# Residual of layer 3 in one vector operation, input loads in a new order, every engine's list re-written

## The chip, the cores and the metric

The kernel runs on the 8 cores of one Trainium2 chip. Each core works on its own eighth of the batch and nothing is exchanged between them. The metric is the device time of the slowest core in microseconds (us); a time is the median over several executions.

## The reference, cut to what matters

64 graphs of 128 nodes with 256 features pass through four residual layers. Each layer normalises its input over the features, applies ReLU, runs a graph network on the result `h` and adds what comes out to `x`:

```
h = relu(layernorm(x));  x = x + L0(h, adj)     # attention by one softmax over the nodes of a graph
h = relu(layernorm(x));  x = x + L1(h, adj)     # q k^T scores, exp, weighted by adj
h = relu(layernorm(x));  x = x + L2(h, adj)     # tanh, leaky, exp, weighted by adj
h = relu(layernorm(x));  x = x + L3(h, adj)     # hypergraph convolution, twice
# L3: z = layer_norm(relu(conv(h, W1, b1)));  y = conv(z, W2, b2);  return y + h
```

The last line is what the change is about. Layer 3 has a residual of its own, so the output is `x + (y0 + b2) + h`, with `h` the normalised, rectified input of layer 3, `b2` a bias row and `y0` the second convolution without its bias.

## The kernel before, in words

Each core has 8 graphs, worked on as 4 pairs (`g` = 0 to 3). `XA[g]` and `XB[g]` (128 nodes x 2 graphs x 256 features, fp32) hold `x` in turn; layer 3 finds its input in `XB[g]`, and the output is built in `XA[g]`. Every layer of every pair is cut into steps (`norm3.1` is the normalisation of layer 3 for pair 1), and each engine has a list, `ORDER`, of the steps in which it runs them. An engine takes its list strictly in order; a step that waits for a semaphore holds everything behind it on that engine. The loads are issued by SyncE, one after the other on one queue, in an order written out in the code (lines 259 to 278), ahead of the waits for the stores (L281, L282).

TensorE does all products and transposes. Most products are split in three: each fp32 factor is made into a high part and a low part in fp32r, ScalarE (ACT) making the high part (`hi...`, lines L441, L580, L415) and VectorE (DVE) the low one (`lo...`, L628, L636). DVE also does the statistics (`stats`, `aggr`, `eps`, `neg`: L596 to L615), the residual additions (`x1` to `x3`: L753, L796, L826), the small softmax steps of layer 0 (`w0` L730, `wrow` L737, `prow` L744 and L746, `soft` L749), and at the end the variance of the hidden layer (`var_h`, L644 to L651), its scaling (`z`, L657) and the output (`out`, L662). GpSimd (POOL) makes `rstd` (a power, L309), the masked adjacency (`masked`, L366 and L368), parts of the weights, the bias products `bqk` (L332, L334), and sums.

The opening: SyncE's queue brings `wqk0`, `x` of pair 0 in two halves, `cols` (small columns, among them the mask), `adjT` of pair 0, `wqk1`, `wv0`, then the rest. On TensorE `m0` uses `wqk0`; `gather0.0` needs the masked adjacency, for which POOL needs `cols` and `adjT`; `vecs` and `m1` use `wqk1` (and `vecs` needs `bqk`); `project0_a.0` is the first step of the long run of split products.

The residual of layer 3, per pair, is made in three operations before the output step `out` adds the product to `xb`:

```
# ACT, scaleH: two activations, XA = H * rstd      (H = relu(x - mean); rstd follows later)
# POOL, xb:    xb = XB + b2
# POOL, xbh:   xb = xb + XA                         (waits for both)
# DVE, out:    XA = psum + xb
```

The step `z` of DVE overwrites `H[g]` and waits for `xbh.g`. Lists as they stood in the places that matter:

```
"scalar":  norm3.0 scaleR.0 tanh2.1 y2.1 exp2.1 scaleH.0 hi3.0 ... scaleR.2 scaleH.1 scaleH.2 ... square_1.3 scaleH.3
"gpsimd":  rstd2.3 xb.0 xb.1 rstd3.1 xbh.0 xb.2 ... xbh.1 xbh.2 rstd_h_b.0 rstd_h_a.0 xb.3 ... xbh.3
```

Of the kernel before, what the change touches and what calls it, by code (L numbers as in the profile page):

```python
# [21 lines left out]
ORDER = {  # L22
    "tensor": """
        m0 turn0.0 gather0.0 vecs m1 project0_a.0 turn0.1 gather0.1 project0_b.0 project0_a.1 turn_w.0
        project0_b.1 turn0.2 turn_soft.0 gather0.2 turn0.3 gather0.3 turn_w.1 project0_a.2 project0_b.2
        turn_soft.1 project0_a.3 turn_w.2 turn1.0 gram.0 project0_b.3 gram.1 turn_soft.2 mix1.0 values1a.0
        turn1.1 turn_w.3 scores1.0 values1b.0 values1a.1 mix1.1 turn_soft.3 average1.0 gram.2 turn1.2
        scores1.1 values1b.1 bw2 mix1.2 turn2.0 values1a.2 average1.1 scores1.2 values1b.2 turn1.3 hidden2.0
        gram.3 turn_s.0 average1.2 turn2.1 mix1.3 values1a.3 average2.0 scores1.3 values1b.3 turn2.2 turn_D.0
        hidden2.1 average1.3 turn_s.1 hidden2.2 gather.0 average2.1 turn_s.2 turn2.3 first_0.0 first_1.0  # L30
        turn_D.1 hidden2.3 average2.2 turn_s.3 second_b.0 turn_D.2 gather.1 second_a.0 average2.3 first_1.1
        gather.2 turn_sq.0 turn_D.3 first_0.1 first_0.2 gather.3 first_1.2 second_b.1 second_a.1 first_0.3
        turn_sq.1 first_1.3 second_a.2 turn_sq.2 scatter_a.0 scatter_b.0 second_b.2 second_a.3 turn_sq.3
        scatter_a.1 second_b.3 scatter_b.1 scatter_b.2 scatter_a.2 scatter_a.3 scatter_b.3
    """,
    "vector": """
        stats0.0 aggr0.0 eps0.0 neg0.0 has.0 lo_m0 lo0.0 stats0.1 aggr0.1 eps0.1 has.1 neg0.1 stats0.2 binv.0
        aggr0.2 eps0.2 binv.1 stats0.3 lo0.1 aggr0.3 eps0.3 neg0.2 w0_b.0 w0_a.0 lo_m1 neg0.3 wrow.0 w0_a.1
        out_vecs prow.0 wa soft.0 x1.0 w0_b.1 lo0.2 stats1.0 aggr1.0 wrow.1 eps1.0 lo0.3 prow.1 shift1.0
        w0_a.2 w0_b.2 soft.1 x1.1 stats1.1 wrow.2 aggr1.1 eps1.1 prow.2 lo1.0 w0_b.3 w0_a.3 shift1.1 soft.2  # L40
        x1.2 stats1.2 has.2 wrow.3 aggr1.2 lo1.1 prow.3 binv.2 eps1.2 has.3 p1.0 shift1.2 soft.3 x1.3 x2.0
        stats2.0 aggr2.0 lo1.2 stats1.3 neg2.0 eps2.0 aggr1.3 eps1.3 p1.1 deg.0 binv.3 shift1.3 out_bw2 lo2.0
        x2.1 stats2.1 aggr2.1 p1.2 neg2.1 eps2.1 s2.0 lo1.3 asum leaky.0 x2.2 a2.0 stats2.2 lo2.1 aggr2.2
        neg2.2 eps2.2 x3.0 stats3.0 aggr3.0 p1.3 eps3.0 neg3.0 scaleG.0 s2.1 lo2.2 x2.3 leaky.1 stats2.3
        aggr2.3 a2.1 neg2.3 s2.2 deg.1 eps2.3 lo3.0 x3.1 leaky.2 stats3.1 lo2.3 deg.2 aggr3.1 a2.2 eps3.1
        lo_h_0.0 neg3.1 scaleG.1 s2.3 lo_h_1.0 x3.2 leaky.3 stats3.2 aggr3.2 a2.3 scaleG.2 neg3.2 eps3.2 lo3.1
        deg.3 x3.3 stats3.3 aggr3.3 eps3.3 scaleG.3 neg3.3 lo3.2 var_h_a.0 lo_h_1.1 var_h_b.0 lo_h_0.1 lo3.3
        lo_h_0.2 z_a.0 z_b.0 lo_h_1.2 var_h_b.1 var_h_a.1 lo_h_0.3 z_b.1 lo_h_1.3 out_a.0 var_h_a.2 z_a.1
        out_b.0 var_h_b.2 var_h_a.3 z_b.2 out_a.1 z_a.2 var_h_b.3 out_b.1 z_a.3 z_b.3 out_b.2 out_a.2 out_a.3
        out_b.3  # L50
    """,
    "scalar": """
# [1060 lines left out]
```

## Time and profile before

| | us |
|---|---|
| median of 3 runs | 106.33 (106.16 to 106.65) |
| the profiled execution, its own time | 105.61 |
| its span on the slowest core (core 3) | 103.5 |
| spans of the 8 cores | 102.4 to 103.5 |
| TensorE busy in the span | 97.0 |
| DVE, ACT, POOL busy | 83.1, 72.5, 69.7 |

The span runs from the first to the last instruction of a core; the execution's own time has about 2.1 us around it. All times inside the trace count from the span's start. TensorE is busy for 94% of the span, so what its idle places cost and what could open new ones decides the time; the other engines' totals matter only where TensorE waits for them.

### The profile page before, as it was taken

Reading aid. Unit: us, or ns where it says so; the run is one execution under the profiler, and the core shown is the slowest. Engines: PE = TensorE matmul, PEld = TensorE weight load, DVE = VectorE, ACT = ScalarE, POOL = GpSimd, SP = SyncE. Lnnn points to the kernel's source line nnn. Section 1 sums busy time; section 2 is a strip of 40 time slices with the busy share of each in tenths; the row PEclk is TensorE's granted clock in tenths of the full one; section 3 lists DMA queues with packets and bytes.
Section 4 is the critical chain, followed back from the end, with each engine's and each line's share of the span. In section 5 each row is a group of like instructions: output and inputs, shape, how many; then the busy total and the mean of one; then the engine's idle time right before and its main releaser. Section 6 shows DMA issues by size and latency. Waiting matters only on the chain.

```text
span 103.5 us, 2262 instructions; the slowest of 8 cores (102.4 to 103.5 us)
## 1 busy us (share of the span) xinstructions
PE 97.0 (94%) x656; PEld 87.8 (85%) x656; DVE 83.1 (80%) x385; ACT 72.5 (70%) x181; POOL 69.7 (67%) x91
## 2 busy tenths in 40 slices
...
DMA packets 3583, 6.57 MB, mean 64 GB/s; under 512 B 498, under 2 KB 1778, under 8 KB 3572
## 3 DMA queue, kind: packets, MB, share of 16 engines
...
q8 instruction: 5, 0.08, 0.3%
...
HBM read 5.39 MB, written 1.05 MB: 62 GB/s over the span
## 4 chain that ended last, share of the span: by engine, by line
PE 76%; DVE 9%; DMA 8%; issue 2%; SPq 2%; DVEq 0%
PE psum L855 68%; DMA raw<-in_wqk_dram 8%; PE psum L851 7%; DVE XA L662 1%; DVE H L657 1%; DVE XA L796 1%; DVE wrow L746 1%; PE psum L989 1%; DVE stats L596 1%; DVE hT L730 0%; DVE var L648 0%; DVE hT L645 0%; DVE m_lo L672 0%; SPq L257 0%; SPq L262 0%
## 5 line engine op out<-in xcount | busy, mean ns | idle before, releaser
L309 POOL TENSOR_TENSOR rstd<-var,minus_half 128x2 f32<-128x2 f32 x16 | 11.5, 723 | 12.4 <-DVE var L609 12.2
L628 DVE TENSOR_TENSOR hT_lo<-psum,hT_hi 128x512 fp32r<-128x512 f32 x16 | 10.8, 676 | 2.4 <-ACT hT_hi L580 2.3
L431 ACT ACTIVATE H<-XA,nmr 128x256 f32<-128x256 f32 x16 | 7.2, 500 | 6.9 <-DVE nmr L615 6.9
L441 ACT ACTIVATE hT_hi<-psum 128x512 fp32r<-128x512 f32 x12 | 7.2, 598 | 4.6 <-PE psum L851 4.6
L855 PE MATMUL psum<-pw_lo,hidden_hi 128*128 128x258 f32 x32 | 9.6, 300 | 0.1
L855 PE MATMUL psum<-hT_lo,pw_hi 128*128 128x256 f32 x32 | 9.5, 298 | 0.0
L855 PE MATMUL psum<-pw_hi,hidden_lo 128*128 128x258 f32 x32 | 9.1, 283 | 0.0
L855 PE MATMUL psum<-pw_hi,hidden_hi 128*128 128x258 f32 x32 | 9.0, 282 | 0.0
L855 PE MATMUL psum<-hT_hi,pw_lo 128*128 128x256 f32 x32 | 9.0, 280 | 0.0
L855 PE MATMUL psum<-hT_hi,pw_hi 128*128 128x256 f32 x32 | 8.9, 279 | 0.0
L855 PE MATMUL psum<-vy,eb 128*128 128x257 f32 x32 | 8.6, 390 | 0.1
L851 PE MATMUL psum<-ident,H 128*128 128x128 f32 x48 | 7.3, 275 | 0.0
L855 PE MATMUL psum<-mv_lo,hT_hi 128*128 128x512 f32 x16 | 7.0, 438 | 0.1
L471 ACT ACTIVATE hidden_hi<-psum,cols 128x256 fp32r<-128x256 f32 x16 | 6.7, 483 | 0.0
L460 ACT ACTIVATE raw<-psum,cols 128x256 f32<-128x256 f32 x16 | 6.7, 486 | 0.1
L636 DVE TENSOR_TENSOR hidden_lo<-raw,hidden_hi 128x512 fp32r<-128x512 f32 x8 | 6.1, 760 | 0.7 <-ACT raw L460 0.5
L851 PEld LDWEIGHTS psum<-ident,H 128*128 128x128 f32 x48 | 5.6, 140 | 1.3 <-issue 0.5
L313 POOL TENSOR_TENSOR hT<-hT_hi,hT_lo 128x512 f32<-128x512 f32 x4 | 5.3, 1332 | 1.9 <-DVE hT_lo L628 1.9
L596 DVE BATCH_NORM_STATS2 stats<-XA 128x6 f32<-128x256 f32 x14 | 5.2, 415 | 1.7 <-DMA XA<-in_x_dram 1.6
L399 POOL TENSOR_TENSOR xb<-XB,rows 128x512 f32<-128x512 f32 x4 | 5.3, 1316 | 1.9 <-DVE XB L753 1.9
L855 PEld LDWEIGHTS psum<-pw_lo,hidden_hi 128*128 128x128 f32 x32 | 6.0, 189 | 0.4 <-issue 0.3
L855 PE MATMUL psum<-mv_hi,hT_hi 128*128 128x512 f32 x16 | 6.3, 395 | 0.0
...
## 6 DMA issues: line engine op xcount, KB each, us to landing
...
```

The costliest lines, as they stand in the source:

```text
L309: gp.tensor_tensor(rstd[g][:, :], var[g][:, :], minus_half[:, :], ALU.pow).then_inc(s_ln[g], 1)
L313: gp.tensor_tensor(hT[g][:, :, :, :], hT_hi[g][:, :, :, :].bitcast(F32), hT_lo[g][:, :, :, :].bitcast(F32), ALU.add).then_inc(s_full, 1)
L399: gp.tensor_tensor(xb[g][:, :, :], XB[g][:, :, :], wide(bv_bc), ALU.add).then_inc(s_xv, 1)
L431: last = sc.activation(H[g][:, b, :], X[l][g][:, b, :], ACT.Relu, bias=nmr[g][:, b:b + 1])
L441: sc.activation(hT_hi[g][:, :, :, :], quarters(g, A), ACT.Copy).then_inc(s_hi[l], 1)
L460: last = sc.activation(hidden[g][:, k, :, :], src[:, i, :, :], ACT.Relu, bias=b1_col[:, k:k + 1])
L471: last = sc.activation(hidden_hi[g % 2][:, k, :, :], src[:, i, :, :], ACT.Relu, bias=b1_col[:, k:k + 1])
L596: last = v.bn_stats(stats[g][:, b, :], src[:, b, :])
L628: v.tensor_tensor(hT_lo[g][:, :, :, :].rearrange("p c b n -> p (c b n)"), flat(g, A), hT_hi[g][:, :, :, :].bitcast(F32).rearrange("p c b n ...
L636: v.tensor_tensor(hidden_lo[g % 2][:, half, :, :], hidden[g][:, half, :, :], hidden_hi[g % 2][:, half, :, :].bitcast(F32), ALU.subtract).t ...
L851: return nc.tensor.transpose(dst, src, ident[:, :])
L855: last = mm(dst, a, b, start=(i == 0), stop=(i == len(terms) - 1))
```

## The change

The step `scaleH` of ACT (8 activations of 128x256) and the step `xb` of POOL (4 additions of 128x512) are gone. A new DVE step `addH` makes `XA = H * rstd + XB`, two `scalar_tensor_tensor` of 128x256 per pair, and POOL's `xbh` now is `xb = XA + b2`. The 20 loads are taken from a list `"sync"`, in another order. DVE's step `binv` makes its maximum in two operations of 128x1 in place of one of 128x2. The lists of all engines are new; shown are the stretches that the prediction speaks of.

```diff
+    "sync": """
+        wqk0 x_a x_b wqk1 adjT.0 cols wv0 x.1 x.2 adjT.1 mask_rows x.3 adjT.2 rows w32 wv1 adjT.3 adj w2 w31
+    """,
     "tensor": """
-        m0 turn0.0 gather0.0 vecs m1 project0_a.0 turn0.1 gather0.1 project0_b.0 project0_a.1 turn_w.0
-        project0_b.1 turn0.2 turn_soft.0 gather0.2 turn0.3 gather0.3 turn_w.1 project0_a.2 project0_b.2
-        turn_soft.1 project0_a.3 turn_w.2 turn1.0 gram.0 project0_b.3 gram.1 turn_soft.2 mix1.0 values1a.0
...
-        hidden2.1 average1.3 turn_s.1 hidden2.2 gather.0 average2.1 turn_s.2 turn2.3 first_0.0 first_1.0
-        turn_D.1 hidden2.3 average2.2 turn_s.3 second_b.0 turn_D.2 gather.1 second_a.0 average2.3 first_1.1
-        gather.2 turn_sq.0 turn_D.3 first_0.1 first_0.2 gather.3 first_1.2 second_b.1 second_a.1 first_0.3
-        turn_sq.1 first_1.3 second_a.2 turn_sq.2 scatter_a.0 scatter_b.0 second_b.2 second_a.3 turn_sq.3
-        scatter_a.1 second_b.3 scatter_b.1 scatter_b.2 scatter_a.2 scatter_a.3 scatter_b.3
+        m0 turn0.0 m1 gather0.0 vecs project0_a.0 turn0.1 gather0.1 project0_b.0 project0_a.1 turn_w.0
+        project0_b.1 turn0.2 turn_soft.0 gather0.2 turn_w.1 turn0.3 gather0.3 project0_b.2 project0_a.2
+        turn_soft.1 project0_b.3 gram.0 turn_w.2 turn1.0 project0_a.3 gram.1 mix1.0 turn_soft.2 turn_w.3
...
+        turn_D.0 average1.3 turn_s.1 hidden2.2 gather.0 turn_s.2 average2.1 turn2.3 first_0.0 first_1.0
+        turn_D.1 hidden2.3 average2.2 turn_s.3 second_a.0 gather.1 turn_D.2 second_b.0 average2.3 first_1.1
+        gather.2 first_0.1 turn_D.3 turn_sq.0 first_1.2 first_0.2 second_b.1 gather.3 second_a.1 turn_sq.1
+        first_0.3 first_1.3 second_b.2 scatter_a.0 turn_sq.2 second_a.2 scatter_b.0 second_a.3 turn_sq.3
+        second_b.3 scatter_a.1 scatter_b.1 scatter_a.2 scatter_b.2 scatter_a.3 scatter_b.3
     """,
     "vector": """
-        stats0.0 aggr0.0 eps0.0 neg0.0 has.0 lo_m0 lo0.0 stats0.1 aggr0.1 eps0.1 has.1 neg0.1 stats0.2 binv.0
-        aggr0.2 eps0.2 binv.1 stats0.3 lo0.1 aggr0.3 eps0.3 neg0.2 w0_b.0 w0_a.0 lo_m1 neg0.3 wrow.0 w0_a.1
-        out_vecs prow.0 wa soft.0 x1.0 w0_b.1 lo0.2 stats1.0 aggr1.0 wrow.1 eps1.0 lo0.3 prow.1 shift1.0
...
-        aggr2.3 a2.1 neg2.3 s2.2 deg.1 eps2.3 lo3.0 x3.1 leaky.2 stats3.1 lo2.3 deg.2 aggr3.1 a2.2 eps3.1
-        lo_h_0.0 neg3.1 scaleG.1 s2.3 lo_h_1.0 x3.2 leaky.3 stats3.2 aggr3.2 a2.3 scaleG.2 neg3.2 eps3.2 lo3.1
-        deg.3 x3.3 stats3.3 aggr3.3 eps3.3 scaleG.3 neg3.3 lo3.2 var_h_a.0 lo_h_1.1 var_h_b.0 lo_h_0.1 lo3.3
-        lo_h_0.2 z_a.0 z_b.0 lo_h_1.2 var_h_b.1 var_h_a.1 lo_h_0.3 z_b.1 lo_h_1.3 out_a.0 var_h_a.2 z_a.1
-        out_b.0 var_h_b.2 var_h_a.3 z_b.2 out_a.1 z_a.2 var_h_b.3 out_b.1 z_a.3 z_b.3 out_b.2 out_a.2 out_a.3
...
+        aggr0.2 has.1 out_vecs eps0.2 neg0.2 stats0.3 lo0.1 lo_m1 w0_a.0 aggr0.3 w0_b.0 eps0.3 binv.1 wrow.0
+        w0_a.1 neg0.3 prow.0 w0_b.1 soft.0 x1.0 lo0.2 stats1.0 wrow.1 aggr1.0 lo0.3 eps1.0 prow.1 w0_b.2 wa
...
+        a2.1 s2.2 aggr2.3 neg2.3 eps2.3 deg.2 lo3.0 addH.0 leaky.2 x3.1 lo2.3 stats3.1 a2.2 aggr3.1 lo_h_0.0
+        neg3.1 s2.3 eps3.1 lo_h_1.0 scaleG.1 x3.2 stats3.2 leaky.3 aggr3.2 scaleG.2 eps3.2 a2.3 neg3.2 lo3.1
+        addH.1 deg.3 x3.3 addH.2 lo3.2 stats3.3 aggr3.3 lo_h_1.1 eps3.3 neg3.3 lo_h_0.1 scaleG.3 var_h_a.0
+        var_h_b.0 lo3.3 addH.3 lo_h_0.2 lo_h_1.2 z_a.0 var_h_a.1 var_h_b.1 lo_h_0.3 z_b.0 out_a.0 lo_h_1.3
+        z_a.1 var_h_b.2 var_h_a.2 z_b.1 out_b.0 var_h_a.3 z_a.2 z_b.2 var_h_b.3 out_a.1 out_b.1 z_a.3 z_b.3
+        out_b.2 out_a.2 out_a.3 out_b.3
     """,
     "scalar": """
-        norm0.0 hi0.0 hi_m0 hi_wv0 gathered0.0 norm0.1 hi0.1 hi_m1 gathered0.1 norm0.2 exp0.0 hi_wv1 norm0.3
...
-        hi2.2 norm3.0 scaleR.0 tanh2.1 y2.1 exp2.1 scaleH.0 hi3.0 norm2.3 y2.2 tanh2.2 hi2.3 exp2.2 hi_h_0.0
...
-        scaleR.2 scaleH.1 scaleH.2 relu_1.1 hi3.2 hi_h_1.1 scaleR.3 norm3.3 hi_h_0.1 relu_0.1 hi_h_0.2
...
-        relu_1.3 square_0.3 hi_h_1.3 square_1.3 scaleH.3
+        norm0.0 hi0.0 hi_m0 hi_wv0 gathered0.0 norm0.1 hi_m1 hi0.1 gathered0.1 norm0.2 exp0.0 norm0.3 hi0.2
...
+        hi2.2 norm3.0 tanh2.1 scaleR.0 exp2.1 y2.1 hi3.0 norm2.3 tanh2.2 y2.2 hi2.3 exp2.2 relu_0.0 hi_h_0.0
+        relu_1.0 hi_h_1.0 square_0.0 square_1.0 norm3.1 scaleR.1 tanh2.3 y2.3 exp2.3 hi3.1 scaleR.2 norm3.2
+        relu_1.1 hi3.2 hi_h_1.1 relu_0.1 hi_h_0.1 square_0.1 square_1.1 norm3.3 scaleR.3 relu_1.2 hi_h_0.2
+        hi3.3 square_1.2 relu_0.2 hi_h_1.2 square_0.2 relu_0.3 hi_h_0.3 relu_1.3 hi_h_1.3 square_0.3
+        square_1.3
...
     "gpsimd": """
-        bqk rstd0.0 masked.0 lo_wv0 rstd0.1 masked.1 rstd0.2 rstd0.3 scaled.0 scaled.1 masked.2 masked.3 xv.0
...
-        scaled.3 lo_w31 rstd2.1 xv.2 full1.3 xv.3 lo_w32 rstd2.2 rstd3.0 rstd2.3 xb.0 xb.1 rstd3.1 xbh.0 xb.2
-        rstd3.2 sqsum.0 rstd3.3 xbh.1 xbh.2 rstd_h_b.0 rstd_h_a.0 xb.3 sqsum.1 sqsum.2 rstd_h_b.1 rstd_h_a.1
-        sqsum.3 rstd_h_a.2 rstd_h_b.2 xbh.3 rstd_h_a.3 rstd_h_b.3
+        rstd0.0 bqk masked.0 lo_wv0 rstd0.1 masked.1 rstd0.2 masked.2 scaled.0 rstd0.3 scaled.1 masked.3
...
+        full1.2 lo_w31 rstd2.0 xv.2 full1.3 rstd2.1 xv.3 lo_w32 rstd3.0 rstd2.2 xbh.0 rstd2.3 rstd3.1 sqsum.0
+        rstd3.2 xbh.1 xbh.2 rstd3.3 sqsum.1 rstd_h_a.0 rstd_h_b.0 sqsum.2 rstd_h_a.1 rstd_h_b.1 sqsum.3
+        rstd_h_b.2 rstd_h_a.2 xbh.3 rstd_h_a.3 rstd_h_b.3
     """,
...
-                if step == "xb":
-                    pool.wait_ge(s_X[3], g + 1)
-                    gp.tensor_tensor(xb[g][:, :, :], XB[g][:, :, :], wide(b2_bc), ALU.add).then_inc(s_xb, 1)
                 if step == "xbh":
-                    pool.wait_ge(s_xb, g + 1)
                     pool.wait_ge(s_scaledH, g + 1)
-                    gp.tensor_tensor(xb[g][:, :, :], xb[g][:, :, :], XA[g][:, :, :], ALU.add).then_inc(s_xbh, 1)
+                    gp.tensor_tensor(xb[g][:, :, :], XA[g][:, :, :], wide(b2_bc), ALU.add).then_inc(s_xbh, 1)
...
-                if step == "scaleH":
-                    act.wait_ge(s_h[3], g + 1)
-                    act.wait_ge(s_ln[g], LN[3] + 4)
-                    scaled(XA[g], H[g], rstd[g]).then_inc(s_scaledH, 1)
...
-                    v.tensor_scalar(cnt1[g][:, :], cnt[g][:, :], 1.0, None, ALU.max).then_inc(s_binv, 1)
+                    for b in range(PAIR):
+                        last = v.tensor_scalar(cnt1[g][:, b:b + 1], cnt[g][:, b:b + 1], 1.0, None, ALU.max)
+                    last.then_inc(s_binv, 1)
...
+                if step == "addH":
+                    dve.wait_ge(s_h[3], g + 1)
+                    dve.wait_ge(s_ln[g], LN[3] + 4)
+                    for b in range(PAIR):
+                        last = v.scalar_tensor_tensor(XA[g][:, b, :], H[g][:, b, :], rstd[g][:, b:b + 1], XB[g][:, b, :],
+                                                      ALU.mult, ALU.add)
+                    last.then_inc(s_scaledH, 1)
```

## Rows read from the trace of the kernel before

**Rows 1.** The page, part 1: busy us of each engine, share, instructions.

```profile
PE 97.0 (94%) x656; PEld 87.8 (85%) x656; DVE 83.1 (80%) x385; ACT 72.5 (70%) x181; POOL 69.7 (67%) x91
```

**Rows 2.** Whom TensorE waited for: us in total, times, longest.

```profile
PE psum L855 <- DMA raw<-in_wqk_dram: 0.9, 1, 0.9
```

**Rows 3.** Busy us (instructions) of each engine by stretch, granted clock, DMA.

```profile
60.00:64.00 4.00, 3.90 (x28) 3.47 (x27) 3.74 (x21) 4.00 (x13) 0.00 (x0) 1.00 0.00 0
...
68.00:72.00 4.00, 3.88 (x30) 3.50 (x28) 3.73 (x20) 4.00 (x13) 2.73 (x2) 1.00 0.01 2
...
84.00:88.00 4.00, 4.00 (x36) 4.00 (x35) 2.28 (x5) 3.97 (x10) 3.46 (x3) 1.00 0.00 0
```

**Rows 4.** The chain that ended last: an issue (`cols`), and `wqk1`.

```profile
2.12 0.43 SPq L262
...
3.06 7.79 DMA raw<-in_wqk_dram
```

**Rows 5.** Timeline of POOL in the opening: start, us, engine, line, out<-in.

```profile
6.53 0.19 POOL L332 TENSOR_TENSOR bqk<-cols 128x2 f32<-128x2 f32 x1 [4.68 <-DMA cols<-in_cols_dram]
...
8.11 0.61 POOL L368 TENSOR_TENSOR adm<-adjT,mr 128x256 f32<-128x256 f32 x1
```

**Rows 6.** Timeline of TensorE in the opening.

```profile
10.89 1.05 PE L855 MATMUL psum<-cols,raw 128*128 128x1 f32 x8 [0.92 <-DMA raw<-in_wqk_dram]
...
12.03 1.98 PE L855 MATMUL psum<-raw 128*128 128x257 f32 x8
13.66 0.58 PE L855 MATMUL psum<-mv_lo,hT_hi 128*128 128x512 f32 x1
...
15.35 0.63 PE L851 MATMUL psum<-ident,H 128*128 128x128 f32 x4
```

**Rows 7.** Timeline of TensorE, where layer 0's softmax comes back.

```profile
21.80 0.22 PE L989 MATMUL psum<-ident,wrow 2*128 2x2 f32 x1 [0.21 <-DVE wrow L746]
...
24.61 0.47 PE L855 MATMUL psum<-mv_lo,hT_hi 128*128 128x512 f32 x1
```

**Rows 8.** Timeline of DVE in the same stretch.

```profile
21.68 0.41 DVE L686 CUSTOM_DVE_ANT_0 w2a<-w,rows 128x256 f32<-128x256 f32 x1
...
23.67 0.69 DVE L628 TENSOR_TENSOR hT_lo<-psum,hT_hi 128x512 fp32r<-128x512 f32 x1
```

**Rows 9.** Timeline of TensorE: a split product after another kind of step.

```profile
57.81 0.37 PE L855 MATMUL psum<-pw_lo,hT_hi 128*128 128x258 f32 x1
58.01 0.28 PE L855 MATMUL psum<-pw_hi,hT_lo 128*128 128x258 f32 x1
58.13 0.28 PE L855 MATMUL psum<-pw_hi,hT_hi 128*128 128x258 f32 x1
```

**Rows 10.** Groups by line: count, busy us, mean ns, idle before them.

```profile
L402 POOL TENSOR_TENSOR xb<-XB,rows 128x512 f32<-128x512 f32 x4 | 5.4, 1364 | 0.5 <-DVE XB L826 0.5
...
L436 ACT ACTIVATE XA<-H,rstd 128x256 f32<-128x256 f32 x8 | 3.5, 501 | 0.0
...
L811 DVE SCALAR_TENSOR_TENSOR eb<-ea 128x256 f32<-128x256 f32 x4 | 2.0, 496 | 0.0
```

**Rows 11.** Timeline of DVE, `leaky.1`, `lo_h_1.0`, `x3.2`.

```profile
61.41 0.42 DVE L811 SCALAR_TENSOR_TENSOR eb<-ea 128x256 f32<-128x256 f32 x1
...
70.05 0.69 DVE L636 TENSOR_TENSOR hidden_lo<-raw,hidden_hi 128x512 fp32r<-128x512 f32 x1
...
71.38 0.88 DVE L826 SCALAR_TENSOR_TENSOR XB<-psum,ratio,XA 128x256 f32<-128x256 f32 x2
```

**Rows 12.** Timeline of TensorE: `second_b.0`.

```profile
70.88 0.36 PE L855 MATMUL psum<-pw_lo,hidden_hi 128*128 128x258 f32 x1
```

**Rows 13.** Timeline of POOL and DVE, where both read SBUF.

```profile
89.78 0.74 POOL L385 TENSOR_TENSOR squares<-squares 128x256 f32<-128x256 f32 x1
...
90.11 0.97 DVE L636 TENSOR_TENSOR hidden_lo<-raw,hidden_hi 128x512 fp32r<-128x512 f32 x1
```

**Rows 14.** Timeline of DVE at the end: `out_b.1`.

```profile
98.27 0.41 DVE L662 TENSOR_TENSOR XA<-psum,xb 128x256 f32<-128x256 f32 x1
```

87 lines of the change are left out of this document (46 added, 41 removed).

## The prediction

> **What bounds the kernel now.** The page's first part comes first: TensorE is busy 97.0 us, 94% of the span, and no other engine has more than 80% [rows 1]. The span, 103.5 us on the slowest core, is TensorE's work plus its idle places plus a tail. The waits on TensorE say how little there is to win: the longest behind the warm-up is 0.9 us, for the load of `wqk1` [rows 2]. The table by stretch shows the rest: from 28 us to 95 us TensorE is busy practically throughout; the weak place is 60 to 72 us, where it still is idle 0.10 and 0.12 us in 4 and DVE is busy 3.74 and 3.73 of 4; the granted clock is 1.00 there, the upper of TensorE's two levels (2.4 GHz) [rows 3]. ACT is at 4.00 of 4 in the same rows. So three things can move the time: the opening, DVE between 60 and 80 us, and the tail. 3.5 us off ACT and 5.4 us off POOL [rows 10] buy nothing by themselves, since TensorE does not wait for either.
>
> **The loads and the opening.** `wqk1` is issued at 3.06 us and lands 7.79 us later, at 10.85 [rows 4]. It moves ahead of `cols` and `adjT.0`; then all the bytes that were ahead of `wqk1`, itself included, are ahead of the end of `cols`, so I take 10.85 us as the landing of `cols`, which POOL had at 6.53 [rows 5]. POOL then does again what it did from 6.53 to 8.72 [rows 5] but for `rstd0.0`, which now comes first: about 1.4 us (two operations of `bqk`, the product with the mask, and `adm`, 0.61), so `gather0.0` can start at about 12.3. `m1` runs before it: it takes 1.63 us (12.03 to 13.66) [rows 6] from a landing of `wqk1` that is at best 0.94 us earlier (it takes the place at 2.12 for that at 3.06 [rows 4]) and at worst unchanged, so it ends between 11.5 and 12.5 and is hidden or nearly so. Behind 12.3 come `gather0.0` (0.9) and `vecs` (10.89 to 12.03, 1.14) and `project0_a.0` starts at 14.3 instead of 13.66: +0.65 us [rows 6].
>
> This loss is given back. `project0_a.0` took 1.69 us to the next step, 0.28 more than the 1.4 of its kind, as `turn0.1` waited for ACT's `norm0.1`, which hangs on the landing of `x.1` and not on TensorE; a later TensorE finds it done [rows 6]. Before `turn_soft.0` TensorE waited 0.4 us in all (0.21 of it shown) for DVE's `prow.0` [rows 7]; `out_vecs`, some 0.5 us of small copies, is no longer ahead of `prow.0`, so the softmax is back when it was. 0.65 - 0.28 - 0.38 is zero. Then `wa` leaves the place ahead of `lo0.2` (two operations like the 0.41 us one at 21.68, 0.8 us); `lo0.2` ended at 24.36 and `project0_a.2` started at 24.61, about 0.35 us after TensorE could have [rows 7, 8]. With `lo0.2` earlier that wait goes: -0.35. What could take it back is `adjT.3`, now behind `rows`, `w32` and `wv1`, which holds `masked.3` on POOL and so `gather0.3`. I take -0.15 at 25 us, with -0.35 and +0.65 as bounds.
>
> **TensorE's own list.** A split product that follows another kind of step gives its second matmul after 0.20 us instead of 0.12 (57.81, 58.01, 58.13) [rows 9]: a change of kind costs 0.08. Counted in the lists, there are 27 changes into split products before and 29 after: +0.15 us.
>
> **DVE from 60 to 76 us.** `addH` is two operations of 128x256 with both tensors in SBUF. The trace has no such pair. The nearest from below is `leaky.1`, one such operation in 0.42 us, two of them 0.84 end to end and about 0.7 overlapped; from above it is `x3.2`, 0.88 for a pair with one input in PSUM [rows 11]. I take 0.75 (nearer `leaky`, whose inputs lie as here), 3.0 us in all. Up to the end of `lo_h_1.0` (70.74, after which `second_b.0` started at 70.88, so TensorE did wait for it [rows 11, 12]) DVE gains `addH.0`, +0.75, and loses `scaleG.1`, which goes behind it, -0.36 (one input in PSUM and 128x256, as the 0.41 us of `out_b.1` [rows 14], less overlap). POOL's two `xb` of 64.9 to 67.6 are gone, and DVE operations that run beside a POOL operation are longer: `leaky` is 496 ns in the mean [rows 10] against the 0.42 of `leaky.1` [rows 11], beside which POOL was idle (0.00 in 60 to 64 [rows 3]). That gives back 0.2 at most places. Sum +0.2, bounds -0.2 and +0.6. The instruction behind `addH.0` is `leaky.2`, for which `exp2.2`, `a2.2` and `average2.2` wait; it is covered by `hidden2.3`, which TensorE has to do ahead of `average2.2` in any case. `deg.2` (0.75 us) now stands ahead of `lo3.0`, and TensorE may wait 0.5 us at `first_0.0` for it, but that wait ends before `lo_h_1.0` and is not added. POOL's `xbh.0` now holds `rstd2.3` until `addH.0` is done, near 68 us; `s2.3` needs it near 70.
>
> It also hits later places: `average2.3`, `first_1.2` and `first_0.3` each have DVE's result just in time by my walk through the lists, with `addH.1` and `addH.2` ahead of `lo3.2`. From 80 us on DVE had much room, 2.28 of 4 busy in 84 to 88 [rows 3], so this is +0.1, bounds 0 and +0.4; without that room it would be 1.5, the two `addH`.
>
> **POOL and DVE on one port.** A DVE operation of 0.69 us took 0.97 when it began at 90.11 inside a POOL operation that ended at 90.52, as if it stood until then [rows 11, 13]. The Trainium skill, "SBUF — State Buffer", section "Who interferes with whom", has this as a rule: a DVE instruction with two SBUF inputs and a GpSimd one that reads SBUF exclude each other for their whole length. This trace agrees. The rule speaks against `addH`, which has two SBUF inputs; its price is below among the rivals, from rows. `binv`'s second operation of 128x1 is a small one on DVE before 50 us, where TensorE is never without work, and I cost it at nothing; without that cover it is some 0.1 us a pair.
>
> **The tail.** `scatter_a.1` moves behind `second_b.3`, which ends 0.25 us sooner; `out_a.1`, as long as `out_b.1` (0.41, 0.34 with overlap) [rows 14], then stands between `var_h_b.3` and the last `z`, where DVE was busy throughout but also had to wait for POOL's `rstd_h_b.3`. About -0.1; bounds -0.1 and +0.4. ACT's `scaleH.3` was last in its list and nothing of the tail hung on it.
>
> **Sum.** -0.15 + 0.15 + 0.2 + 0.1 - 0.1 = +0.2 us on the profiled execution's 105.61 (span 103.5 and 2.1 around it), 105.8. That execution is 0.7% under the median, so for the median 106.33 + 0.2 = 106.5.
>
> **Rivals.** *No measurable change* (forecast): within 0.5%, 0.53 us, the least that a measurement of this kernel can tell: 105.8 to 106.9. Chance 0.37.
>
> *DVE becomes the bound (slower).* `addH.0` costs 0.88 plus a stand behind a POOL operation (0.3, the 0.97 against 0.69 of [rows 11, 13]), `scaleG.1` gives nothing back as `x3.2` and `a2.3` come behind it before `average2.3`, and `addH.1` and `addH.2` push `lo3.2` too: 1.2 at 70 us, 0.4 later, less 0.6, the idle time that DVE had in 60 to 72 us (0.26 and 0.27 in the two stretches shown [rows 3], 0.11 in the one between). +1.0: 107.3. It decides as soon as `addH.0` costs more than that 0.6 of room. For it: DVE at 3.7 of 4 and `second_b.0` tied to `lo_h_1.0`. Against: DVE may arrive at 60 us sooner. Together with an opening that keeps its +0.65: chance 0.33.
>
> *The loads pay (faster).* If `wqk1` lands 0.94 us sooner and `cols` right behind it, `project0_a.0` starts no later than before. TensorE still waits for `norm0.1`, but what DVE no longer has ahead of `prow.0` and `lo0.2` then counts in full, -0.38 and -0.35, DVE keeps this lead and costs its lower bound, -0.2, the tail -0.1, the list +0.15: -0.9, 105.4. For it: the wait of 0.9 is the largest that there is. Against: `gather0.0` waits for POOL's three operations behind `cols`. Chance 0.30.
>
> **Range.** The outer cases are 105.4 and 107.3; widened by the bounds of the small terms, 105.3 to 107.6. Faster 0.30, same 0.37, slower 0.33.
>
> **What the profile after would show.** Right: `gather0.0` near 12.3 with POOL's `bqk` waiting for `cols` to about 10.8; `project0_a.0` near 14.3; `project0_b.2` (first after `gather0.3`) near 24.3; `addH` pairs of 0.7 to 0.8 us; the first `second` step within 0.4 us of 70.88; DVE busy some 2.5 us more, ACT 3.5 and POOL 5 less; last output as before. Wrong: a TensorE wait for DVE above 0.5 us between 60 and 85 us, `adjT.3` later than 23 us, or a first run of split products that begins before 13.6.

## The result, and the profile after

The changed kernel takes 106.34 us, the median of 20 runs (105.85 to 108.07); the kernel before, now also with 20 runs, has 105.73 us. The ratio is 1.0082, interval 1.0055 to 1.0109: slower by 0.8%, about 0.87 us. The ratios, here and below, compare only executions in which the cores of neither die showed a lower granted clock and a longer span than the others; the medians are of all of them and differ by 0.61 us. The new median lies inside the stated range, 105.3 to 107.6, and near the forecast of 106.5. That nearness is luck: the three runs of before that the forecast started from lay higher than the twenty (106.33 against 105.73). Taken as a change, the forecast was "within 0.5%" and +0.2 us, and the measured change is beyond that.

The first part of the page of the changed kernel (one row: busy time and share of the span, 104.3 us, of each engine):

```profile
PE 95.0 (91%) x656; PEld 86.3 (83%) x656; DVE 86.3 (83%) x397; ACT 69.4 (67%) x173; POOL 64.0 (61%) x87
```

Against [rows 1], DVE is busy 3.2 us more, ACT 3.1 and POOL 5.7 less; 2.5, 3.5 and 5 were forecast. TensorE has less busy time in a longer span: it waits more. The groups of waits on TensorE, core 2 (who waits, whose result it waits for; us in all, number, the longest):

```profile
PE psum L860 <- ACT H L435: 2.0, 2, 1.6
PE psum L860 <- DVE w L729: 1.4, 2, 0.8
...
PE psum L864 <- DMA raw<-in_wqk_dram: 0.9, 1, 0.9
...
PE psum L864 <- DVE H L656: 0.4, 1, 0.4
```

The first row is mostly the opening: `turn0.0` waits 1.65 us for ACT's `norm0.0`, and core 4 of the kernel before shows the same wait (1.60), so it comes and goes with the landing of the loads. The row to see is the second: TensorE waits 1.4 us for the `w` of layer 0's softmax (`w0_a` and `w0_b`, L729), of which the kernel before shows no wait at all (its longest behind the warm-up was the 0.9 for a load [rows 2]). The table by stretch says where (busy of each engine, in the order PE, PEld, DVE, ACT, POOL, then clock and DMA; first the changed kernel):

```profile
28.00:32.00 4.00, 3.20 (x20) 2.63 (x19) 3.93 (x20) 2.37 (x7) 2.76 (x4) 1.00 0.00 0
32.00:36.00 4.00, 3.43 (x28) 3.16 (x27) 3.93 (x22) 2.72 (x5) 3.92 (x4) 1.00 0.01 2
60.00:64.00 4.00, 4.00 (x30) 3.45 (x28) 3.96 (x18) 3.69 (x10) 1.36 (x2) 1.00 0.00 0
68.00:72.00 4.00, 4.00 (x32) 3.65 (x31) 3.80 (x16) 4.00 (x11) 1.38 (x3) 1.00 0.01 2
```

The same view of the kernel before has this for the first two:

```profile
28.00:32.00 4.00, 4.00 (x25) 3.37 (x23) 3.53 (x19) 2.06 (x6) 3.31 (x4) 1.00 0.00 0
32.00:36.00 4.00, 4.00 (x35) 3.87 (x34) 3.77 (x22) 3.14 (x8) 3.87 (x3) 1.00 0.01 2
```

TensorE was busy 4.00 of 4 in both stretches and is now busy 3.20 and 3.43, at the same clock. From 60 us on, where the forecast looked for trouble, it is as busy as in [rows 3]. In the 8 us that are short of TensorE's work, DVE is at 3.93 of 4. But DVE got no new work there. What it got is seen in its own rows (the timeline of DVE, core 2, changed kernel: start, duration, instruction):

```profile
25.73 0.30 DVE L745 TENSOR_SCALAR wrow<-erow,einv 2x128 f32<-2x128 f32 x1
...
26.30 0.41 DVE L685 CUSTOM_DVE_ANT_0 w2a<-w,rows 128x256 f32<-128x256 f32 x1
...
26.64 2.10 DVE L685 CUSTOM_DVE_ANT_0 w2a<-w,rows 128x256 f32<-128x256 f32 x1
...
32.40 1.41 DVE L745 TENSOR_SCALAR wrow<-erow,einv 2x128 f32<-2x128 f32 x1
```

The two operations of `wa` (L685) have one shape, and one takes 0.41 us, the other 2.10. The two of `prow` (L745) have one shape, and one takes 0.30, the other 1.41. No wait is printed beside any of them: the time stands in the instruction's own duration, so no view of waits shows it. POOL at the same time:

```profile
25.77 0.70 POOL L317 TENSOR_TENSOR rstd<-var,minus_half 128x2 f32<-128x2 f32 x1
26.43 2.03 POOL L348 TENSOR_TENSOR raw<-raw,cols 128x1024 f32<-128x1024 f32 x1
...
32.45 1.29 POOL L321 TENSOR_TENSOR hT<-hT_hi,hT_lo 128x512 f32<-128x512 f32 x1
```

Each slow DVE operation ends within 0.3 us behind the POOL operation that it overlaps (28.74 against 28.46; 33.81 against 33.74). They stand until POOL is done. From here on a *stand* is such a piece of an instruction's own duration in which it does not get on because the other of the two engines is at work. Not every POOL operation causes one: beside `rstd` (L317, 128x2) the first of the two `prow` takes its 0.30. TensorE's rows follow the slow ones:

```profile
28.83 0.61 PE L864 MATMUL psum<-bhas,has 128*128 128x129 f32 x4
30.24 0.27 PE L860 MATMUL psum<-ident,w 128*2 128x128 f32 x1 [0.80 <-DVE w L729]
...
34.10 0.22 PE L998 MATMUL psum<-ident,wrow 2*128 2x2 f32 x1
34.88 0.27 PE L860 MATMUL psum<-ident,w 128*2 128x128 f32 x1 [0.57 <-DVE w L729]
```

`turn_w.2` starts 1.41 us behind `gram.0` and `turn_w.3` 0.78 us behind `turn_soft.2`; the second experiment, without these stands, shows 0.44 and 0.15 between the same starts. That makes 1.6 us. In the kernel before, the two operations of `prow` that are nearest took 0.27 us (26.47 and 31.10), outside the spans of POOL's long operations, and `wa`, of which [rows 8] shows the first operation at 21.68, was done by 22.5 us.

To put every run on one scale I divide TensorE's time into three: the *start*, up to the first product behind `gather0.3`; the *middle*, from there to the start of `first_1.3`; and the *tail*, to the start of `scatter_b.3`. The numbers are medians over the 8 cores, worked out from the timelines:

| | start | middle | tail |
|---|---|---|---|
| before | 24.40 | 63.63 | 11.39 |
| changed | 23.79 | 65.20 | 11.25 |
| difference | -0.6 | +1.6 | -0.1 |

The middle has little spread: 63.59 to 63.67 over the cores of before, 65.16 to 65.21 over those of the changed kernel. The start has much: 23.60 to 24.68 over the cores of before, 22.98 to 24.21 over those of the changed kernel. Most of that spread comes with the landing of the loads (`wqk1` lands between 9.34 and 10.85 us on the cores of before). From DVE's first `wrow.0` to the end of the start it is gone: 4.81 us before (4.81 to 4.82 over the cores), 4.08 in the changed kernel (4.07 to 4.12). So 0.73 us gained behind `wrow.0` are sure; what the new order of the loads does ahead of it, one pair of profiles can't tell. The sum of the three differences, +0.8, agrees with the measured 0.87 us. The start and the tail gained, and the middle lost 1.57. The excess of `wa` (1.69 us) and of `prow.2` (1.14) is there on all 8 cores.

**Theory A**, formed from this: the whole loss is DVE standing behind POOL's long operations at `wa` and at `prow.2`, since `wa` was moved beside `beta` (L348) and the new lists put `prow.2` beside `full1.0` (L321). The residual costs nothing. **Theory B** (the forecast's slower rival): the eight operations of `addH` (L815) load DVE, and the middle is longer for that. **Theory C**: the new order of the loads costs the time.

### The profile page after: what moved, and what is told of

It is laid out like the page before. It is cut to its first block, busy times and chain, and to the rows that moved or that the text cites. A ratio compares the mean times of both kernels' runs of the same rounds, so it can differ in the third digit from the quotient of the medians.

```text
span 104.3 us, 2258 instructions; the slowest of 8 cores (103.2 to 104.3 us)
## 1 busy us (share of the span) xinstructions
PE 95.0 (91%) x656; PEld 86.3 (83%) x656; DVE 86.3 (83%) x397; ACT 69.4 (67%) x173; POOL 64.0 (61%) x87
## 4 chain that ended last, share of the span: by engine, by line
PE 65%; DVE 15%; DMA 7%; issue 5%; SPq 2%; ACT 1%; POOL 1%; DVEq 0%; POOLq 0%; ACTq 0%
PE psum L864 59%; DMA cols<-in_cols_dram 7%; PE psum L860 6%; DVE w2a L685 2%; DVE XB L752 2%; DVE XA L661 1%; DVE stats L595 1%; DVE H L656 1%; DVE hT_lo L627 1%; DVE hT L729 1%; ACT H L435 1%; DVE wrow L736 1%; POOL adm L376 1%; ACT erow L526 0%; DVE var L647 0%
## 5 line engine op out<-in xcount | busy, mean ns | idle before, releaser
L317 POOL TENSOR_TENSOR rstd<-var,minus_half 128x2 f32<-128x2 f32 x16 | 12.1, 757 | 17.9 <-DVE var L608 17.8
L410 POOL TENSOR_TENSOR xb<-XA,rows 128x512 f32<-128x512 f32 x4 | 5.3, 1322 | 7.4 <-DVE XA L815 7.4
L427 ACT ACTIVATE H<-XB,nmr,rstd 128x256 f32<-128x256 f32 x8 | 4.4, 593 | 4.7 <-DVE nmr L620 4.7
L391 POOL TENSOR_TENSOR squares<-squares 128x512 f32<-128x512 f32 x4 | 5.2, 1306 | 3.2 <-ACT squares L483 3.2
L864 PE MATMUL psum<-mv_hi,hT_lo 128*128 128x512 f32 x16 | 6.3, 392 | 0.0
```

What stands on the lines that cost most here:

```text
L317: gp.tensor_tensor(rstd[g][:, :], var[g][:, :], minus_half[:, :], ALU.pow).then_inc(s_ln[g], 1)
L391: gp.tensor_tensor(sq[:, 0:2, :, :], sq[:, 0:2, :, :], sq[:, 2:4, :, :], ALU.add).then_inc(s_sqsum, 1)
L410: gp.tensor_tensor(xb[g][:, :, :], XA[g][:, :, :], wide(b2_bc), ALU.add).then_inc(s_xbh, 1)
L427: last = sc.activation(H[g][:, b, :], X[1][g][:, b, :], ACT.Relu, bias=nmr[g][:, b:b + 1], scale=rstd[g][:, b:b + 1])
L864: last = mm(dst, a, b, start=(i == 0), stop=(i == len(terms) - 1))
```

## The experiments

Every ratio is against the kernel before, measured beside it. The timelines are of core 2.

**1. `wa` one step earlier.** Changed kernel, one pair of names swapped in DVE's list:

```
-  ... eps1.0 prow.1 w0_b.2 wa soft.1 ...
+  ... eps1.0 prow.1 wa w0_b.2 soft.1 ...
```

> The changed kernel (1.008 of the kernel before) with wa and w0_b.2 swapped in DVE's list, so that the second operation of wa starts some 0.34 us sooner, ahead of POOL's 2 us product. Theory A (DVE stands behind POOL's long operations between 26 and 34 us): the second wa operation takes 0.41 us instead of 2.10, the wait of TensorE at turn_w.2 (0.97 us over its own time) goes, and the time falls by 0.6 to 1.0 us, to 0.999 to 1.003 of the kernel before. Theory B (addH makes DVE the bound from 60 us on): the time stays at 1.008, as DVE's lead is eaten there. Theory C (the loads): 1.008 too.

Measured: 0.998, interval [0.9926, 1.0034], the middle 64.16 instead of 65.20. Its DVE and POOL in one timeline (core 2):

```profile
25.44 0.41 DVE L684 CUSTOM_DVE_ANT_0 w2a<-w,rows 128x256 f32<-128x256 f32 x1
...
25.78 0.41 DVE L684 CUSTOM_DVE_ANT_0 w2a<-w,rows 128x256 f32<-128x256 f32 x1
...
25.91 2.04 POOL L347 TENSOR_TENSOR raw<-raw,cols 128x1024 f32<-128x1024 f32 x1
...
30.90 1.29 POOL L320 TENSOR_TENSOR hT<-hT_hi,hT_lo 128x512 f32<-128x512 f32 x1
30.91 1.35 DVE L744 TENSOR_SCALAR wrow<-erow,einv 2x128 f32<-2x128 f32 x1
```

`wa` now goes ahead of POOL's product and takes 0.41 us twice. `prow.2` still begins beside POOL's sum and takes 1.35. One of the two stands is away, and so is 1.0 us of the middle. The ratio is just under the expected 0.999 to 1.003.

**2. Both stands away.** The first experiment's list, and the scaling of `prow` in the form that also writes an accumulated sum (to a place that is free by then):

```
-  v.tensor_scalar(wrow, erow, einv, None, ALU.mult)
+  v.tensor_scalar(wrow, erow, einv, 0.0, ALU.mult, ALU.add, accum_out=wmax)
```

> As the kernel with wa first, and prow's scaling of 2x128 in the form that also writes its accumulator. Theory A: the scaling of pair 2 takes 0.3 us instead of 1.41 beside POOL's addition, the wait at turn_w.3 (0.65 us over its own time) goes too, and the time is 0.4 to 0.7 us below that of wa first alone, 0.993 to 0.998 of the kernel before, faster than it. Theories B and C: no gain, 1.006 to 1.010 (the accumulator read costs DVE 0.08 us four times).

Measured: 0.9899 [0.9823, 0.9974] and, measured a second time, 0.9895 [0.9854, 0.9935]; medians 104.9 and 104.8 us. That is faster than the 0.993 to 0.998 expected of the first. The middle is 63.51 and 63.47. So with `addH` in place and without the two stands the middle is 0.1 us *shorter* than before's 63.63. What was expected of the second measurement:

> The kernel with wa ahead of w0_b.2 and prow's scaling in the form that writes its accumulator, a second time: by theory A 0.985 to 0.996 of the kernel before and 1.3 to 2.0% under the changed one, with 63.5 us for that stretch; by theory B or C within 0.5% of the changed one.

**3. The form of `prow` alone.** The changed kernel with its own list, and in `prow` the form with `accum_out=wmax`, as above:

> The changed kernel with only prow's scaling in the form that writes its accumulator, wa where the change has it. Theory A: the stand of 1.41 us goes, that of wa (2.10 us) stays; 0.3 to 0.7 us under the changed kernel, 1.001 to 1.006. If prow's stand only mattered because wa's stand ahead of it had made DVE late: 1.006 to 1.010.

Measured: 0.9901 [0.986, 0.9942], middle 63.48, better than I expected: `wa`, which this edit doesn't touch, stood no longer either. DVE and POOL in one timeline (core 2):

```profile
25.20 0.41 DVE L684 CUSTOM_DVE_ANT_0 w2a<-w,rows 128x256 f32<-128x256 f32 x1
25.29 2.42 POOL L347 TENSOR_TENSOR raw<-raw,cols 128x1024 f32<-128x1024 f32 x1
...
25.54 0.41 DVE L684 CUSTOM_DVE_ANT_0 w2a<-w,rows 128x256 f32<-128x256 f32 x1
...
30.29 0.34 DVE L744 TENSOR_SCALAR_CACHE_REDUCE wrow<-erow,einv 2x128 f32<-2x128 f32 x1
...
30.51 1.30 POOL L320 TENSOR_TENSOR hT<-hT_hi,hT_lo 128x512 f32<-128x512 f32 x1
```

POOL's product now takes 2.42 us instead of the 1.90 that it takes alone: this time POOL stood, for about the 0.5 us that `wa` was running. `wa` had moved by 0.04 us against the reciprocal ahead of it and against POOL's product. So the stand at `wa` was a matter of a few hundredths of a microsecond, and 1.7 us hung on it. Both kernels do the same on all 8 cores. Which of the two goes first can't be read from the recorded starts: POOL's product begins ahead of the second `wa` in both, by 0.21 us in the changed kernel and by 0.25 here, and here the second `wa` went first all the same. Since this kernel also loses the stand at `wa`, it can't separate the two; the first experiment does that.

**4. `wa` moved in the kernel before.** Before's own lists, only `wa` moved:

```
-  ... out_vecs prow.0 wa soft.0 ...  w0_a.2 w0_b.2 soft.1 ...
+  ... out_vecs prow.0 soft.0 ...  w0_a.2 w0_b.2 wa soft.1 ...
```

> The kernel before with one step moved in DVE's list: wa from ahead of soft.0 to behind w0_b.2, where the changed kernel has it. Theory A (the loss is a stand of DVE behind POOL): one of wa's two operations meets POOL's 2 us product and takes 1.5 to 2.1 us instead of 0.41, TensorE waits at turn_w.2, and the kernel becomes 0.3 to 1.0 us slower, 1.003 to 1.010, less up to 0.35 us that lo0.2 gains from the free place. If the stand is only there with the other new lists: 0.997 to 1.000.

Measured: 1.0274 [1.0176, 1.0372], from two executions; the middle 65.67 (65.42 to 67.15) instead of 63.63, the start 23.76 instead of 24.40. DVE and POOL in one timeline (core 2):

```profile
27.53 0.73 DVE L685 CUSTOM_DVE_ANT_0 w2a<-w,rows 128x256 f32<-128x256 f32 x1
28.05 1.35 POOL L342 TENSOR_TENSOR raw<-raw 128x512 f32<-128x512 f32 x1
28.19 1.50 DVE L685 CUSTOM_DVE_ANT_0 w2a<-w,rows 128x256 f32<-128x256 f32 x1
```

The move alone puts the loss into the kernel before, with another POOL operation, and by more than I expected. The three parts add up to 1.4 us more than before; what the ratio has beyond that stays open. The run also shows what the move was good for. From `wrow.0` to the end of the start it is 4.53 us instead of 4.81, so 0.28 us. The rest of the 0.64 lies ahead of `wrow.0`, where the edit changes nothing.

**5. The opening alone.** Before's lists but for the head of three of them:

```
-SyncE    wqk0 x_a x_b cols adjT.0 wqk1 wv0 ...
+SyncE    wqk0 x_a x_b wqk1 adjT.0 cols wv0 ...
-TensorE  turn0.0 gather0.0 vecs m1
+TensorE  turn0.0 m1 gather0.0 vecs
-POOL     bqk rstd0.0
+POOL     rstd0.0 bqk
```

> The kernel before with wqk1 loaded ahead of adjT.0 and cols, m1 ahead of gather0.0 and rstd0.0 ahead of bqk; all else as before. By the account of the prediction: project0_a.0 0.5 to 0.7 us later than before, of which turn0.1 and turn_soft.0 give back most; without the moves of out_vecs and wa nothing more, so 0.998 to 1.005. If the new loads are the cause of the loss: 1.008.

Measured: 1.0029 [0.9977, 1.008]; start 24.30, middle 63.64, tail 11.39, each within 0.1 us of before. The interval alone would just admit the 1.008 of theory C, but the loss is in the middle, and the middle is unchanged: the loads are not its cause. Whether they cost something in the start this pair can't tell. The five profiles with the loads as before have `project0_a.0` at 12.8 to 13.5 us (medians over the cores), the nine with the new order at 13.2 to 13.8.

**6. The residual alone.** The new residual on before's lists:

```
-ACT   scaleH.0 to scaleH.3
-POOL  xb.0 to xb.3
-DVE   lo3.0 x3.1 ... lo3.1 deg.3 x3.3 stats3.3 ... lo3.3
+DVE   lo3.0 addH.0 x3.1 ... lo3.1 addH.1 deg.3 x3.3 addH.2 stats3.3 ... lo3.3 addH.3
```

> The kernel before with the residual change alone: addH on DVE (behind lo3.0, lo3.1, x3.3, lo3.3), no scaleH, no xb; all other lists, the loads and binv as before. Theory A: addH is not the cause, the time is within 0.3 us of the kernel before, 0.997 to 1.004. Theory B: addH costs 0.87 us a pair on DVE where TensorE waits for it, 1.006 to 1.012.

Measured: 1.0383 [1.0299, 1.0466]: 4% slower, which neither theory had. The middle is 67.55, the tail 12.14. DVE and POOL in one timeline (core 2):

```profile
68.85 1.00 POOL L316 TENSOR_TENSOR rstd<-var,minus_half 128x2 f32<-128x2 f32 x1 [4.93 <-DVE var L607]
...
69.82 1.26 POOL L409 TENSOR_TENSOR xb<-XA,rows 128x512 f32<-128x512 f32 x1
...
70.00 1.63 DVE L634 TENSOR_TENSOR hidden_lo<-raw,hidden_hi 128x512 fp32r<-128x512 f32 x1 [0.18 <-issue]
...
75.86 1.90 DVE L812 SCALAR_TENSOR_TENSOR XA<-H,rstd,XB 128x256 f32<-128x256 f32 x2
```

`lo_h_1.0`, 0.69 us before [rows 11], takes 1.63 beside POOL's addition of the bias, and the pair of `addH.1` takes 1.90. It is the stand again, in other places: without the `xb` and waiting for `addH`, POOL's remaining operations came to lie beside DVE's critical ones. These two stands are 2.0 us of the 3.9 that the middle loses. The rest is not separated. `addH.2` (0.87 us at 79.72, with no stand) lies ahead of the `lo3.2` for which TensorE waits 1.28 us, so on before's lists the plain work of `addH` may be paid as well.

**7. The changed kernel with the old residual.** The new lists, with `scaleH` and `xb` put back in places of my choice:

```
-DVE   addH.0 to addH.3
+ACT   y2.1 scaleH.0 hi3.0 ... scaleR.2 scaleH.1 ... scaleR.3 scaleH.2 ... scaleH.3
-POOL  rstd2.2 xbh.0 rstd2.3 rstd3.1 sqsum.0 ... xbh.1 xbh.2 rstd3.3
+POOL  rstd2.2 rstd2.3 xb.0 xb.1 rstd3.1 xbh.0 xb.2 sqsum.0 ... xbh.1 rstd3.3 xbh.2 xb.3
```

> The changed kernel with the residual as it was (scaleH on ACT, xb and xbh on POOL, no addH), all new lists and loads kept. Theory A: as the changed kernel, 1.006 to 1.011 of the kernel before, with the second wa operation still near 2.1 us. Theory B: the loss goes, 0.998 to 1.002.

Measured: 1.0773 [1.0695, 1.0851]; `wa` and `prow.2` stand as in the changed kernel (excess 1.69 and 1.14 us), and the middle is 71.75. The group of waits on TensorE (core 3):

```profile
PE psum L860 <- POOL squares L392: 2.8, 1, 2.8
```

POOL's list, with `xb` back in it, is itself the bound in my version. So this run says nothing on what the residual costs, and the numbers of both theories for it (1.006 to 1.011, 0.998 to 1.002) are far out. It does say that the new lists, as I put `scaleH` and `xb` back into them, need the short POOL list.

**8. `addH` out of DVE's tight stretch.** The second experiment's kernel with all `addH` put behind 80 us, where DVE had room [rows 3], and `xbh` with them:

```
+DVE   var_h_b.0 addH.0 addH.1 lo3.3 addH.2 ... z_b.0 addH.3 out_a.0
+POOL  rstd_h_b.0 xbh.0 xbh.1 sqsum.2 ... rstd_h_b.1 xbh.2 sqsum.3 ... rstd_h_a.2 xbh.3 rstd_h_a.3
```

> As the kernel with both mends (0.990), and addH.0 and addH.1 only behind var_h_b.0, where DVE is idle 2.1 us, addH.2 behind lo3.3, addH.3 behind z_b.0; xbh follows on POOL. If addH costs nothing where it is (theory A): within 0.2 us of the kernel with both mends, 0.988 to 0.993. If its 0.87 us ahead of leaky.2 and lo3.2 are paid by TensorE (theory B): another 0.4 to 0.9 us off, 0.982 to 0.987.

Measured: 1.0413 [1.0345, 1.0481]; my own expectation missed. The middle is 63.50, against 63.51 with three `addH` in it: in these lists they cost TensorE nothing between 60 and 80 us. The tail is 16.76 instead of 11.25. DVE and POOL in one timeline (core 2):

```profile
85.17 2.73 POOL L409 TENSOR_TENSOR xb<-XA,rows 128x512 f32<-128x512 f32 x2
85.41 2.77 DVE L815 SCALAR_TENSOR_TENSOR XA<-H,rstd,XB 128x256 f32<-128x256 f32 x2
...
87.85 1.46 POOL L390 TENSOR_TENSOR squares<-squares 128x512 f32<-128x512 f32 x1
88.11 2.89 DVE L634 TENSOR_TENSOR hidden_lo<-raw,hidden_hi 128x512 fp32r<-128x512 f32 x2
```

A place with idle time on DVE is no cheap place if POOL is at work in it: the pair of `addH` takes 2.77 us instead of 0.87, the `lo_h` behind it stand too, and TensorE waits 4.7 us for `hidden_lo`.

**9. The residual alone, late.** Much the same placement on before's lists:

```
+DVE   lo_h_0.1 addH.0 addH.1 lo3.3 lo_h_0.2 z_a.0 z_b.0 addH.2 ... z_b.1 addH.3
+POOL  rstd_h_a.0 xbh.0 sqsum.1 xbh.1 sqsum.2 ... rstd_h_a.1 xbh.2 sqsum.3 ... rstd_h_b.2 xbh.3
```

> The kernel before with the residual change alone, addH in the idle place of DVE from 83 us on and not behind lo3.0 and lo3.1. If the loss of the residual change alone (1.038) came from the places of addH and not from the operations: within 0.5% of the kernel before, 0.995 to 1.005. If it came from the change itself (POOL and DVE reading SBUF together): 1.02 or more.

Measured: 1.048 [1.0377, 1.0583]; start 24.01, middle 63.89, tail 16.24. The middle is back within 0.3 us of before, and the tail loses 4.85 us. That is the "1.02 or more" of what was expected, in another place than in 6.

**10. The kernel before without its own stands.** Before, with `prow` and `binv` as here:

```
-  v.tensor_scalar(wrow, erow, einv, None, ALU.mult)
+  v.tensor_scalar(wrow, erow, einv, 0.0, ALU.mult, ALU.add, accum_out=wmax)
-  v.tensor_scalar(cnt1, cnt, 1.0, None, ALU.max)
+  for b in range(PAIR): v.tensor_scalar(cnt1[:, b:b + 1], cnt[:, b:b + 1], 1.0, None, ALU.max)
```

> The kernel before with prow's scaling in the form that writes its accumulator and binv's maximum in two operations of 128x1, so that neither stands behind POOL (0.72 us at 21.0, 0.69 us at 36.7 in the kernel before, against 0.27 and 0.16). Theory A: the stand at 21.0 lies on the way to turn_soft.0, which waits 0.4 us; the one at 36.7 is off it. So 0.1 to 0.4 us faster, 0.996 to 0.999. If stands of this form cost TensorE nothing in the kernel before: 1.000.

Measured: 0.9924 [0.9876, 0.9971]. Before had one such stand on the path, `prow.0` beside POOL's `adm` (0.72 us at 21.03); here (core 2, DVE and POOL in one timeline):

```profile
20.25 0.33 DVE L745 TENSOR_SCALAR_CACHE_REDUCE wrow<-erow,einv 2x128 f32<-2x128 f32 x1
20.28 0.61 POOL L367 TENSOR_TENSOR adm<-adjT,mr 128x256 f32<-128x256 f32 x1
...
20.52 0.65 DVE L685 CUSTOM_DVE_ANT_0 w2a<-w,rows 128x256 f32<-128x256 f32 x1
```

`prow.0` takes 0.33 us beside the same POOL operation, but the first `wa` behind it now stands in its place, 0.65 us instead of 0.40. The start is 23.60 instead of 24.40, the middle 63.66 as before. Only 0.13 us of that lies behind `wrow.0` (4.68 against 4.81), where the edit acts; the rest lies ahead of it and is of the size by which profiles with the same opening differ (24.40 for before, 23.80 in 6). The interval of the ratio begins at 0.3 us of gain, and what the profile explains is 0.13; the rest stays open.

**11. The changed kernel again**, measured beside 3 and 10:

> The changed kernel as it is, beside the mended one on one chip: 1.006 to 1.011 of the kernel before; 65.2 us from the first product behind gather0.3 to first_1.3, 1.6 us more than the kernel before.

Measured: 1.0044 [1.0011, 1.0077]; start 23.42, middle 65.18, tail 11.25. This is under the expected 1.006 to 1.011, but the intervals overlap; the middle is the same to 0.02 us, and the start is 0.37 shorter in the same program.

All on one scale:

| | start | middle | tail | ratio |
|---|---|---|---|---|
| before | 24.40 | 63.63 | 11.39 | 1 |
| changed | 23.79 | 65.20 | 11.25 | 1.0082 |
| 1 `wa` earlier | 23.63 | 64.16 | 11.25 | 0.998 |
| 2 both stands away | 23.73 | 63.51 | 11.25 | 0.990 |
| 3 form of `prow` alone | 23.74 | 63.48 | 11.25 | 0.990 |
| 4 before, `wa` moved | 23.76 | 65.67 | 11.39 | 1.027 |
| 5 opening alone | 24.30 | 63.64 | 11.39 | 1.003 |
| 6 residual alone | 23.80 | 67.55 | 12.14 | 1.038 |
| 7 old residual in new lists | 23.71 | 71.75 | 11.65 | 1.077 |
| 8 as 2, `addH` late | 23.95 | 63.50 | 16.76 | 1.041 |
| 9 residual alone, late | 24.01 | 63.89 | 16.24 | 1.048 |
| 10 before, no stands | 23.60 | 63.66 | 11.39 | 0.992 |

Theory A holds for the loss in the middle: each stand taken away gives back its part, and both together give back all. Theory B falls with 2 and 8, for the places that the new lists give `addH`, and theory C with 5. A start in this table carries some 0.5 us of chance from the landing of the loads; the middle and the tail don't. The versions of 2 and 3 beat both kernels: 1.0% under before, and with 104.82 and 104.99 us 1.2 to 1.4% under the 106.26 of the changed kernel in 11. Against 10, the kernel before with the same mend (0.992), they are ahead by 0.2 to 0.3%, which the intervals don't tell from nothing. What the change is worth once the stands are gone stays open.

## Where the prediction held and where it failed, by its own steps

**What bounds the kernel: right as far as it went.** It named three places that could move the time, the opening, DVE in 60 to 80 us, and the tail. It left out the stretch of 25 to 36 us because TensorE was busy throughout there. But DVE was at 3.53 and 3.77 of 4 in the two stretches from 28 to 36 us, hardly less than the 3.73 for which the other stretch was called weak.

**The opening: right in its terms, to 0.1 us by luck.** The changed kernel on TensorE, slowest core:

```profile
9.56 2.00 PE L864 MATMUL psum<-raw 128*128 128x257 f32 x8 [0.87 <-DMA raw<-in_wqk_dram]
...
12.11 1.10 PE L864 MATMUL psum<-H,adm 128*128 128x256 f32 x4 [0.54 <-POOL adm L376]
...
14.23 0.47 PE L864 MATMUL psum<-mv_lo,hT_hi 128*128 128x512 f32 x1
...
24.15 0.58 PE L864 MATMUL psum<-mv_lo,hT_hi 128*128 128x512 f32 x1
```

`gather0.0` was forecast at 12.3 (12.11), `project0_a.0` at 14.3 (14.23), the first product behind `gather0.3` at 24.3 (24.15; before 24.61 [rows 7]). The cores of this one execution have `project0_a.0` anywhere from 12.93 to 14.30 us, so a hit to 0.1 on one core is chance; over the profiles above the new order makes it about half a microsecond later, and +0.65 was forecast. What was argued from `norm0.1`, `prow.0` and `wa` held: from `project0_a.0` to the end of the start it is 9.95 us instead of 10.93 (medians over the cores), 0.98 given back where 0.28, 0.38 and 0.35 were named. One reason in it was incomplete: a part of `prow.0`'s lateness in before was a stand (10 above), not `out_vecs` alone.

**`wa`: the step that failed.** "Then `wa` leaves the place ahead of `lo0.2` [...] -0.35." The gain was real, 0.28 us in experiment 4. The move was costed only where `wa` left, not where it came to: 1.69 us of standing in its new place, of which 1.0 reached TensorE (experiment 1), and another 0.65 through `prow.2`, whose new neighbour wasn't looked at either (experiments 1 and 2: 64.16 against 63.51). The sum had no term for 25 to 36 us, on the ground that TensorE is busy throughout from 28 us on; the middle lost 1.57 us there. Its row was to be had: POOL's 1.90 us product (L340 before) ran from 26.72 to 28.62, and the moved `wa` was bound to come near it.

**TensorE's list: not separated.** It was put at +0.15 us. With the stands gone the middle is 0.1 us shorter than before, so this term and that of `addH` together are about -0.1.

**`addH`: a little low in its price, too dear in its effect.** All 8 operations in the changed kernel (the view of the tile: least, mean and greatest ns, when, shape), and one pair:

```profile
L815 DVE SCALAR_TENSOR_TENSOR XA<-H,rstd,XB x8: 474/476/480, 65.7 to 88.1; 128x256 f32<-128x256 f32 x8
```

```profile
65.67 0.87 DVE L815 SCALAR_TENSOR_TENSOR XA<-H,rstd,XB 128x256 f32<-128x256 f32 x2
```

The pair takes 0.87 us and was taken as 0.75. Of the +0.2 and +0.1 put for 60 us and later, nothing arrived (experiment 8). `second_a.0`, the first `second` step, starts at 71.92 against the 70.88 of before, 1.04 later; but `gather.0` was already 1.17 later, so the stretch between them was slightly shorter. A late `second` step was named as the sign of DVE's load; here the lateness had come from 30 us.

**One port, POOL and DVE: the right mechanism, costed at the wrong operations.** The forecast took 0.3 us a stand from [rows 13] and put it against `addH` alone. No `addH` stood in the changed kernel. The same lock held `wa` for 1.69 us and `prow.2` for 1.14. In both the stand lasted as long as POOL's operation still ran, whatever the size of DVE's: `prow` works on 2x128 elements. The Trainium skill, "SBUF — State Buffer", section "Who interferes with whom", lets the plain form of `tensor_scalar` contend and excepts the one that writes its accumulator. The runs agree: 1.35 to 1.41 us for the plain form, 0.33 and 0.34 for the accumulating one. The same section says that the order of issue decides who stands, and not the shape. The runs show that either engine can be the one to stand (POOL's product 2.42 us instead of 1.90 in experiment 3) and that 0.04 us can turn it; the recorded starts don't bear out more, as POOL's product begins ahead of the second `wa` in the changed kernel and in experiment 3 alike, and `prow.2` stands though it begins 0.05 us ahead of POOL's sum.

**The tail: right,** -0.14 against -0.1.

**The rivals.** "DVE becomes the bound" gave 107.3 us; the ratio on the 106.33 it started from gives 107.2. The size agrees, the mechanism doesn't: it was placed in 60 to 80 us and hung on `addH`'s work, and neither was so. The likeliest case was therefore wrong, and 0.33 for slower, if for another reason, was too little. The signs named for it are split. The first `second` step was 1.04 us late, where 0.4 was allowed, for the reason above; a TensorE wait for DVE above 0.5 us did come, but at 30 and 35 us, not between 60 and 85.

**What stays open.** The residual's own worth can't be read from one clean pair of kernels: each way of putting it in or taking it out (6 to 9) made new stands or a new bound. What is shown is that its DVE part costs TensorE nothing where the change puts it. Open too is by what rule one of the two engines goes first when both begin within a few tenths of a microsecond.
